# Cross-attention in one launch: all low halves of x on VectorE, another order at a change of batch, six late value units over the ramp

### What does this kernel compute?

```python
def _sdpa(q, k, v):                      # 20 heads of 32
    s = einsum('bhqd,bhkd->bhqk', q, k) / sqrt(32)
    return einsum('bhqk,bhkd->bhqd', softmax(s, axis=-1), v)

# hidden_states x: (32, 512, 640); context: (32, 77, 1024); all float32
residual = hidden_states
q = _heads(hidden_states @ to_q_w)       # 640 x 640
h_txt = _sdpa(q, _heads(ctx @ to_k_w), _heads(ctx @ to_v_w))   # 1024 x 640 each
out = _merge(h_txt) @ to_out_w + to_out_b + residual
```

### What was edited?

Every low half of x is made on VectorE; GpSimd makes none, and one semaphore counts them instead of two. On VectorE, in the phases in which x changes batch, the copy of q goes ahead of two transposes, a low half goes ahead of the maxima, and the split of the value sums (`W`) goes ahead of the second maxima (`H`); on ScalarE the copy of the value sums (`K`) goes ahead of `X14`. The first four phases get tables of their own. Six value units are late instead of four: units 2 and 3 of the last block but one and the four of the last. `F0` stays ahead of the ramp, `F1 F2` are in phase 0, `F3 F4` in phase 1, `F5` in phase 2.

```diff
--- before.py
+++ after.py
@@ -65,26 +65,34 @@
     return [[(word[0], int(word[1:] or 0)) for word in step.split()] for step in steps]
 
 
-TENSOR = orders("S V Q2 O-8 Q3 O-7 F1 F2",
-                "S V O-8 Q2 O-7 F3 Q3",
+TENSOR = orders("S V Q2 O-8 Q3 O-7",
+                "S V O-8 Q2 O-7 Q3",
                 "S V Q2 O-8 Q3 O-7",
                 "S V Q2 O-8 Q3 O-7",
                 "S V Q2 O-8 Q3 O-7")
-SCALAR = orders("K U V S0 S1 S2 S3 S4 S5 S6 F1 S7 F2",
-                "K U V S0 S1 S2 S3 S4 F3 X5 X6 X7 X8 X9 S5 S6 S7 D2",
+SCALAR = orders("K U V S0 S1 S2 S3 S4 S5 S6 S7",
+                "K U V S0 S1 S2 S3 S4 X5 X6 X7 X8 X9 S5 S6 S7 D2",
                 "K U V S0 S1 S2 S3 S4 S5 S6 S7",
                 "K U V S0 S1 S2 S3 S4 S5 S6 S7 X10 X11 X12 X13",
-                "X14 K U V S0 S1 S2 S3 S4 S5 S6 S7 D3")
+                "K X14 U V S0 S1 S2 S3 S4 S5 S6 S7 D3")
 VECTOR = orders("P-9 M H W Z-9 R0 R1 T0 R2 T1 Q2 R3 T2 R4 T3 P-8 R5 T4 Z-8 R6 T5 Y5 Q3 R7 T6 Y6 T7 Y7",
-                "P-7 M H W Z-7 R0 Y8 R1 T0 P-6 R2 T1 Z-6 R3 T2 Y9 R4 T3 Q2 T4 L5 L7 L9 P-5 R5 R6 T5 R7 T6 Q3 T7",
+                "P-7 M H W Z-7 R0 Y8 R1 T0 P-6 R2 T1 Z-6 R3 T2 Y9 R4 T3 Q2 T4 L5 L6 L7 L8 L9 P-5 R5 R6 T5 R7 Q3 T6 T7",
                 "M H W Z-5 R0 R1 T0 R2 T1 Q2 R3 T2 R4 T3 P-4 R5 T4 Z-4 R6 T5 Y10 Q3 R7 T6 Y11 T7",
-                "P-3 M H W Z-3 R0 R1 T0 Y12 R2 T1 Q2 R3 T2 R4 T3 P-2 R5 T4 Z-2 R6 T5 Y13 Q3 R7 T6 L10 T7 L12",
-                "P-1 Z-1 Y14 M L14 H W R0 R1 T0 R2 T1 Q2 R3 T2 R4 T3 P0 R5 T4 R6 T5 Q3 R7 T6 T7 Z0")
-POOL = orders("W N0 N1 N2 N3 N4 N5 N6 N7 F1 F2",
-              "W N0 N1 N2 N3 N4 L6 L8 N5 N6 N7 F3",
-              "W N0 N1 N2 N3 N4 N5 N6 N7",
-              "W N0 N1 N2 N3 N4 N5 N6 N7 L11 L13",
-              "W N0 N1 N2 N3 N4 N5 N6 N7")
+                "P-3 M H W Z-3 R0 R1 T0 Y12 R2 T1 Q2 R3 T2 R4 T3 P-2 R5 T4 Z-2 R6 T5 Y13 Q3 R7 T6 L10 T7 L11 L12",
+                "P-1 Z-1 Y14 L13 M L14 W H R0 R1 T0 R2 T1 Q2 R3 T2 R4 T3 P0 R5 T4 R6 T5 Q3 R7 T6 T7 Z0")
+POOL = orders("W N0 N1 N2 N3 N4 N5 N6 N7", "W N0 N1 N2 N3 N4 N5 N6 N7", "W N0 N1 N2 N3 N4 N5 N6 N7",
+              "W N0 N1 N2 N3 N4 N5 N6 N7", "W N0 N1 N2 N3 N4 N5 N6 N7")
+TENSOR_FIRST = orders("S Q2 Q3 F1 F2", "S Q2 F3 F4 Q3", "S V Q2 Q3 F5", "S V Q2 Q3")
+SCALAR_FIRST = orders("S0 S1 S2 S3 S4 S5 S6 F1 S7 F2",
+                      "S0 S1 S2 S3 S4 F3 X5 X6 X7 X8 X9 F4 S5 S6 S7 D2",
+                      "K U V S0 S1 S2 S3 S4 S5 S6 S7 F5",
+                      "K U V S0 S1 S2 S3 S4 S5 S6 S7 X10 X11 X12 X13")
+VECTOR_FIRST = orders("M H R0 R1 T0 R2 T1 Q2 R3 T2 Q3 R4 T3 R5 T4 R6 T5 Y5 R7 T6 Y6 T7 Y7",
+                      "M H R0 Y8 R1 T0 R2 T1 Q2 R3 T2 Y9 R4 T3 T4 L5 L6 L7 L8 L9 R5 R6 T5 R7 Q3 T6 T7",
+                      "M H W R0 R1 T0 R2 T1 Q2 R3 T2 R4 T3 Q3 R5 T4 R6 T5 R7 T6 T7 Y10 Y11",
+                      "M H W R0 R1 T0 Y12 R2 T1 Q2 R3 T2 R4 T3 Q3 R5 T4 R6 T5 Y13 R7 T6 L10 T7 L11 L12")
+POOL_FIRST = orders("N0 N1 N2 N3 N4 N5 N6 F1 N7 F2", "N0 N1 N2 N3 N4 F3 F4 N5 N6 N7", "W N0 N1 N2 N3 N4 N5 N6 N7 F5",
+                    "W N0 N1 N2 N3 N4 N5 N6 N7")
 SYNC = orders("A C1 B", "A G-2 B", "A B", "A C2 B", "A G-1 B")
 TENSOR_END = orders("O152 V156 V157 O153 E158 O154 E159 O155 O156 O157 O158 O159")[0]
 VECTOR_LAST = orders("P-1 Z-1 M H W R0 R1 T0 P0 R2 T1 R3 T2 R4 T3 P1 R5 T4 R6 T5 P2 R7 T6 T7")[0]
@@ -182,13 +190,24 @@
         flat = ctx_t[j % 2][:, :, :, :].rearrange("p a k t -> p (a k t)")[:, 0:2 * KC * LAST]
         return flat.rearrange("p (a k t) -> p a k t", a=2, k=KC)
 
+    LATE_UNITS = [(BLOCKS - 2, u) for u in (2, 3)] + [(BLOCKS - 1, u) for u in range(VU)]
+    LATE = (CC + VU) * BLOCKS - len(LATE_UNITS)
+
     def first_unit(kind, j):
 
+        if j == BLOCKS - 1 and kind == "K":
+            return LATE - CC
         if j < 2:
             return CC * j if kind == "K" else 2 * CC + VU * j
         return (CC + VU) * j + (CC if kind == "V" else 0)
 
-    LATE = first_unit("V", BLOCKS - 1)
+    def value_number(j, u):
+
+        return LATE + LATE_UNITS.index((j, u)) if (j, u) in LATE_UNITS else first_unit("V", j) + u
+
+    def early_units(j):
+
+        return [u for u in range(VU) if (j, u) not in LATE_UNITS]
 
     def bank_of(n):
 
...
@@ -303,7 +322,7 @@
                                  ACT.Copy, scale=SCALE).then_inc(unit_copied, 1)
 
         def value_out(j, u, late_bank=None):
-            n, rows = first_unit("V", j) + u, v_units(j)[u][1]
+            n, rows = value_number(j, u), v_units(j)[u][1]
             source = bank_of(n) if n < LATE else late_bank
             act.wait_ge(unit_done, n + 1)
             act.wait_ge(unit_stored[n % OUTS], DMA * (n // OUTS))
...
@@ -449,7 +468,7 @@
             keys(j)
             if j < BLOCKS - 1:
                 values(j)
-        return lambda u, late_bank: value_unit(BLOCKS - 1, u, late_bank)
+        return lambda i, late_bank: value_unit(*LATE_UNITS[i], late_bank)
 
     return {"sync": sync, "gpsimd": gpsimd, "scalar": scalar, "vector": vector, "tensor": tensor,
             "unit_done": unit_done, "unit_copied": unit_copied, "wait_stored": wait_stored,
...
@@ -557,13 +575,18 @@
             row, column = divmod(2 * (2 * (t // 2) + h - 2) + t % 2, QT)
             return neg_second[:, 2 + row, column:column + 1]
 
-        def steps(order, k):
+        def steps(order, k, first=None):
 
             m, r = divmod(k, CC)
-            for kind, off in (VECTOR_LAST if order is VECTOR and k == PHASES - 1 else order[r]):
-                if kind in "QF" or kind == "O":
-                    index = off if kind == "F" else 2 * k + off
-                    valid = m == 0 if kind == "F" else 0 <= index < GROUPS
+            table = order[r]
+            if k < len(TENSOR_FIRST) and order is not SYNC:
+                table = first[k]
+            elif order is VECTOR and k == PHASES - 1:
+                table = VECTOR_LAST
+            for kind, off in table:
+                if kind in "QO":
+                    index = 2 * k + off
+                    valid = 0 <= index < GROUPS
                 elif kind in "PZYXL":
                     index = 2 * CC * m + off
                     valid = 0 <= index < GROUPS
...
@@ -658,7 +681,7 @@
                         if k >= 1:
                             read_probs(2 * k - 2)
                             read_probs(2 * k - 1)
-                        if k == 3:
+                        if k == CC:
                             project["wait_stored"](sp, project["units"])
                         if k == PHASES - 1:
                             sp.wait_ge(q_done, GROUPS)
@@ -700,21 +723,12 @@
                 nc.gpsimd.tensor_tensor(o_t[b % 2][:, 1, g, :], pv_raw, o_t[b % 2][:, 0, g, :].bitcast(F32),
                                         ALU.subtract).then_inc(ot_low_first, 1)
 
-            def xt_low_part(b, c):
-                pool.wait_ge(xt_high, CC * b + c + 1)
-                nc.gpsimd.tensor_tensor(x_t[:, 1, c, :], x_turned[b % XT][:, c, :], x_t[:, 0, c, :].bitcast(F32),
-                                        ALU.subtract).then_inc(xt_low_odd, 1)
-
-            for c in (1, 3):
-                xt_low_part(0, c)
             for k in range(PHASES):
-                for kind, index in steps(POOL, k):
+                for kind, index in steps(POOL, k, POOL_FIRST):
                     if kind == "N":
                         normalise(2 * k + index // QT, index % QT)
                     elif kind == "W":
                         ot_low_part(2 * k - 4)
-                    elif kind == "L":
-                        xt_low_part(*divmod(index, CC))
                     elif kind == "F":
                         late_store(index)
             ot_low_part(GROUPS - 4)
@@ -743,10 +757,10 @@
 
             def copy_values(n):
                 act.wait_ge(pv_done, n + 1)
+                if n > 0:
+                    act.wait_ge(ot_low_first, n // 2)
                 if n == 0:
-                    project["wait_stored"](act, project["units"])
-                else:
-                    act.wait_ge(ot_low_first, n // 2)
+                    project["wait_stored"](act, project["units"] - 1)
                 nc.scalar.activation(pv_raw, bank_of("V", n)[:, :], ACT.Copy).then_inc(pv_copied, 1)
 
             def ot_high_part(n, source):
...
@@ -854,6 +868,8 @@
             def turn_x(b, c):
                 if c == 0:
                     dve.wait_ge(x_loaded, DMA * (P // SQ) * (b + 1))
+                if b == 2 and c == 0:
+                    dve.wait_ge(project["unit_done"], project["units"])
                 if b >= XT:
                     dve.wait_ge(out_turned, CC * (b - XT) + c + 1)
                 nc.vector.transpose(x_turned[b % XT][:, c, :].rearrange("p (n q) -> p n q", q=SQ),
@@ -862,7 +878,7 @@
             def xt_low_part(b, c):
                 dve.wait_ge(xt_high, CC * b + c + 1)
                 nc.vector.tensor_tensor(x_t[:, 1, c, :], x_turned[b % XT][:, c, :], x_t[:, 0, c, :].bitcast(F32),
```

(29 more changed lines are left out.)

### What does the profiler show before the change?

How to read it: one execution, slowest core, us unless ns; L and a number is a source line. 1 busy time by engine, 2 the same in 40 slices (tenths; PEclk the granted TensorE clock), 3 DMA queues, 4 the chain that set the end, 5 groups by cost and what they waited for, 6 DMA issues and landing times.

```text
span 1775.9 us, 38827 instructions
## 1 busy us (share of the span) xinstructions
PE 1727.6 (97%) x13536; PEld 1369.4 (77%) x13536; DVE 1260.9 (71%) x2459; ACT 1081.8 (61%) x5676; POOL 699.0 (39%) x878
## 2 busy tenths in 40 slices
PE   7999999799999999999999999999999999999998
PEld 7999998567777777777777777777777777777776
DVE  5322122678888888888888888888888888888874
ACT  4322112667676767676766767676767676766762
POOL 0111112444444444444444444443544444444441
PEclk9999999989999999999999999999999999999999
DMA  9543112679898989898979797979798979797964
GB/s 223 162 115 103 62 46 68 184 197 225 221 226 218 234 216 238 213 238 218 236 208 241 212 235 211 239 214 238 207 244 205 246 204 245 208 244 209 240 179 111
DMA packets 310768, 354.43 MB, mean 200 GB/s; under 512 B 40328, under 2 KB 195142, under 8 KB 310574
## 3 DMA queue, kind: packets, MB, share of 16 engines
q1 hardware_dynamic: 239758, 298.05, 63.3%
q10 hardware_dynamic: 66528, 41.30, 10.7%
q0 software_dynamic: 4288, 12.62, 2.1%
HBM read 173.07 MB, written 178.81 MB: 198 GB/s over the span
## 4 chain that ended last, share of the span: by engine, by line
PE 75%; DVE 12%; ACT 8%; issue 2%; DMA 1%; SPq 1%; POOL 0%; DVEq 0%; ACTq 0%; POOLq 0%
PE p_ring L1043 26%; PE p_ring L957 22%; PE p_scores L966 7%; PE p_bank L430 7%; ACT probs L739 7%; PE p_bank L411 6%; PE p_ring L1000 6%; DVE x_t L864 3%; DVE turned L829 2%; DVE neg_first L806 1%; DVE out_blocks L881 1%; DVE x_turned L859 1%; DVE x_turned L873 1%; ACT o_t L758 1%; DVE neg_second L809 1%
## 5 line engine op out<-in xcount | busy, mean ns | idle before, releaser
L693 POOL TENSOR_TENSOR probs<-probs,rsum 128x308 f32<-128x308 f32 x640 | 446.8, 700 | 405.1 <-DVE rsum L821 400.3
L957 PE MATMUL p_ring<-x_t,wq_split 128*128 128x512 f32 x2400 | 591.6, 398 | 12.5 <-ACT kv_out L750 5.7
L957 PEld LDWEIGHTS p_ring<-x_t,wq_split 128*128 128x128 f32 x2400 | 448.2, 190 | 169.1 <-ACT kv_out L750 59.6
L1043 PE MATMUL p_ring<-o_t,wo_split 128*128 128x512 f32 x2400 | 573.5, 391 | 2.6 <-DVE o_t L845 2.6
L1043 PEld LDWEIGHTS p_ring<-o_t,wo_split 128*128 128x128 f32 x2400 | 447.9, 188 | 115.2 <-ACT kv_out L750 14.3
L739 ACT ACTIVATE probs<-p_scores,neg_first 128x77 f32<-128x77 f32 x1280 | 393.9, 365 | 18.4 <-DVE neg_second L809 18.4
L739 ACT ACTIVATE probs<-p_scores,neg_second 128x77 f32<-128x77 f32 x1280 | 401.8, 448 | 0.0
L829 DVE STREAM_TRANSPOSE turned<-probs 128x384 f32<-128x384 f32 x640 | 355.4, 555 | 30.7 <-POOL probs L693 29.8
L739 ACT ACTIVATION_READ_ACCUMULATOR probs<-p_scores,neg_second 128x1 f32 x1280 | 375.2, 331 | 0.0
L739 ACT ACTIVATION_READ_ACCUMULATOR probs<-p_scores,neg_first 128x1 f32 x1280 | 316.3, 247 | 0.0
L750 ACT ACTIVATE kv_out<-p_ring 128x512 f32<-128x512 f32 x79 | 46.9, 594 | 365.9 <-PE p_ring L1000 358.8
(11 more groups left out here) (46 smaller groups left out, 1276.0 us busy)
## 6 DMA issues: line engine op xcount, KB each, us to landing
p_scratch<-turned SPq DMA_DIRECT2D x158, 768.0 KB, 5.3
probs_t<-p_scratch SPq DMA_DIRECT2D x316, 256.0 KB
out<-out_blocks SPq DMA_DIRECT2D x126, 320.0 KB, 6.3
x_raw<-in_x ACTq DMA_DIRECT2D x124, 320.0 KB, 7.3
probs_t<-p_scratch SPq DMA_DIRECT2D x158, 104.0 KB
ctx_raw<-in_ctx SPq DMA_DIRECT2D x32, 256.0 KB, 7.6
k_sb<-k_scratch SPq DMA_DIRECT2D x32, 192.5 KB, 6.3
v_sb<-v_scratch SPq DMA_DIRECT2D x158, 38.5 KB
```

What stands on the lines that cost most here:

```text
L693: nc.gpsimd.tensor_tensor(heads_of(t), heads_of(t), rsum[:, n % 2, t, :].unsqueeze(2).to_broadcast([P, HG, N_TXT]), ALU.mult).then_inc(pro ...
L957: last = nc.tensor.matmul(bank_of("Q", n)[:, :], wq_s[:, w, c, g * P:(g + 1) * P], x_t[:, a, c, :], start=c == 0 and i == 0, stop=c == CC ...
L1043: last = nc.tensor.matmul(bank_of("O", n)[:, :], wo_s[:, w, c, k * P:(k + 1) * P], o_t[b % 2][:, o, c, :], start=c == 0 and i == 0, stop=c ...
```

### How fast was the old version?

| | |
|---|---|
| time, median of three | 1777.72 us (1776.17 to 1778.12) |
| profiled execution: time, span | 1777.74 us, 1775.9 us |
| busy: TensorE, VectorE, ScalarE, GpSimd | 97%, 71%, 61%, 39% |
| mean granted TensorE clock | 0.992 |
| context part, TensorE alone | to about 285 us |
| first scores | 299.33 us |
| one value unit on TensorE in the ramp | 24 products, 3.67 us |
| 409 to 1600 us: TensorE busy | 1180.74 of 1191.00 us |
| TensorE clock and busy, 327 to 341 us | 0.76, 9.35 of 14 us |
| TensorE clock and busy, 355 to 373 us | 0.75, 15.99 of 18 us |

### What was expected?

The prediction took TensorE to bound the kernel from about 300 us on. Its terms, 19 us in the rounds plus 7 and 3 us in the ramp, sum to 29 us, so 1777.7 becomes 1749 us; range 1738 to 1764.

### Faster or slower?

Change in run time: -2.3%.

The kernel after takes 1737.44 us (median of four, 1735.86 to 1738.13), the kernel before 1777.92 us in the same comparison: ratio 0.9773, 95% interval 0.9756 to 0.979.

What follows compares the result with a forecast made beforehand.

Steps and rivals of the forecast that it cites:

- TensorE as the bound: From about 300 us on, TensorE bounds the kernel: two groups a phase, five phases (two batches) a round.
- the places of the loss: Positions 4, 1 and 2 of the round, where x changes batch, lose 0.8, 0.5 and 0.6 us, together 1.9 us.
- The low halves as the likely cause: On VectorE a low half takes 1.44 us in the median, 0.68 at its fastest, because GpSimd subtracts at the same time.
- both order effects: At batch changes, early copy of q starts split scores at once; output projection no longer waits behind second maxima; no sizes.
- The step that failed first: Steady rounds: 1.3 of the 1.9 us lost a round come back, in 15 rounds 19 us.
- The step that failed second: Ramp: two more late value units give 7 us, filled gaps and undisturbed halves another 3 us.
- The two more late units: Ramp: two value units, 3.67 us each, fall into gaps of 4.65 and 3.96 us, giving 7 us.
- the other 3 us: Ramp: query projection (6.03 us) and scores (3.52 us) ran at reduced clock; filled gaps and undisturbed halves return 3 us.
- Strongest way to the other side: VectorE's queue becomes the bound: rounds lose 0.7 us, ramp returns 4, about 1784 us; chance of slower 0.03.

### Why the time fell by 40.5 us, and why 29 were forecast

**Main cause.** The kernel is bound by TensorE, and the time fell because TensorE hardly waits any more, where x changes batch, for the low halves of x, for the split of the value sums and for the copy of q, and because value units (parts of the context's value projection that were put off) fill its idle time in the ramp, the first four phases. Three parts carry the 40.5 us. Moving all low halves of x to VectorE alone took the kernel from 1777.6 (the kernel before, measured beside it) to 1761.75 us. The ramp's own tables with six late value units took it further to 1750.95 us. The order at a change of batch took it to 1737.44 us. In the profiled spans, 24.4 us of 40.4 come after the ramp, where a round of five phases, two batches, went from 90.04 to 88.37 us, and 16 us ahead of that.

**TensorE as the bound, and the places of the loss.** Right. The forecast read losses of 0.8, 0.5 and 0.6 us in three of five phases off the distances of the scores, 1.9 us a round. After the change those phases take 17.84, 17.63 and 17.64 us: 1.67 of the 1.9 us are gone.

**The low halves as the likely cause.** The mechanism is shown, its share was too large. The forecast held that VectorE's subtractions take twice their time while GpSimd subtracts, so that moving GpSimd's part over costs VectorE nothing. In the kernel before three low halves took 3.76 us beside GpSimd, of which these are the two rows (VectorE, GpSimd):

```profile
962.49 3.76 DVE L864 TENSOR_TENSOR x_t<-x_raw,x_t 128x512 fp32r<-128x512 f32 x3
...
962.09 3.00 POOL L705 TENSOR_TENSOR x_t<-x_raw,x_t 128x512 fp32r<-128x512 f32 x2 [0.27 <-ACT x_t L768]
```

After the change five take 3.06 us. With GpSimd made to subtract beside them into unused columns they took 4.69 us, a round grew from 88.37 to 91.03 us and the kernel to 1775.57 us, though nobody waited for GpSimd's result. That agrees with the Trainium skill, SBUF — State Buffer, section Who interferes with whom, which says that a VectorE instruction with two SBUF inputs contends with a GpSimd instruction that reads SBUF. In the two rows above the five shared halves lasted 4.16 us from the first start to the last end. GpSimd's two took 2.51 us where VectorE stood idle, so an estimate for one engine after the other is 2.51 and three fifths of 3.06, or 4.3 us: working side by side gained next to nothing. But the low halves alone brought a round only from 90.04 to 89.30 us, 0.74 of the 1.67 us. They repaired the phase in which the first queries of the odd batch are projected (18.10 to 17.63 us), where TensorE's weight loads waited 0.41 us for VectorE's second half, and left the change to the even batch at 18.40 us.

**The order.** Undoing the order alone, with everything else as after, gave 1750.95 us and a round of 89.31 us; so the order is worth 0.94 us a round, more than the low halves. The forecast named both order effects without sizing them. The larger: the output projection waited for the split of the value sums, which stood on VectorE behind a reduction of 0.79 us. With that one swap undone the phase took 18.43 instead of 17.84 us and the kernel 1744.84 us. What is left, 0.37 us, is the scores that came in two halves: with the copy of q ahead of the transpose the phase takes 17.63 instead of 18.01 us. Moving ScalarE's copy of the value sums forward gained nothing while the split stayed late, since the output projection waited for the split anyway (0.34 us in the row of that kernel).

**The step that failed first: 1.3 of 1.9 us a round returned, 19 us in all.** That was a discount without a row behind it. The measured term is 1.67 us a round and 24.4 us to the end, 5.4 of the 11.4 us that the forecast lacks against the profiled spans. The phases without a wait stood in the trace before at 17.63 us, VectorE was idle for over a quarter of the span, and four of the five phases of a round have that length after the change (17.63 or 17.64 us). The fifth takes 17.84: there a single low half on VectorE still takes 1.23 us beside GpSimd's split of the value sums, and the weight loads wait 0.3 us for it (two rows of one such phase, and the wait of the loads from 500 to 1500 us):

```profile
628.79 1.23 DVE L880 TENSOR_TENSOR x_t<-x_turned,x_t 128x512 fp32r<-128x512 f32 x1
628.18 1.29 POOL L723 TENSOR_TENSOR o_t<-kv_out,o_t 128x512 fp32r<-128x512 f32 x1 [6.31 <-ACT o_t L772]
PEld p_ring L971 <- DVE x_t L880: 3.2, 11, 0.3
```

**The step that failed second: 10 us in the ramp.** It measured 16. The two more late units were put at 7 us, and that held: with four of them instead of six the kernel took 1745.56 us, so they are worth 8.1 (6.8 by the start of phase 5 in the profiles). The term that was too small is the other 3 us, for filled gaps and undisturbed halves: 9 us stand in its place. Phase 5 starts at 392.1 us in the kernel before, at 387.0 with the low halves alone moved, at 382.9 with the new tables and four late units, and at 376.1 with all of the change. Besides the TensorE time moved into a gap of 4.65 us, the gap's after-effect went: the projection behind it ran 6.03 us at a granted clock of 0.57, near the lower of the clock's two levels (1.2 of 2.4 GHz), and runs 3.60 us at 1.00 now that a value unit of 3.69 us stands ahead of it. That much the forecast had. Its sum has no line for three waits that stood in the trace before:

```profile
PE p_ring L957 <- ACT kv_out L750: 2.5, 2, 1.5
PE p_ring L957 <- POOL x_t L705: 2.1, 1, 2.1
PE p_ring L430 <- DVE q_t L838: 2.0, 2, 1.7
```

These are TensorE's waits of the kernel before from 285 to 392 us. The second is the first query projection waiting for GpSimd's low half, which took 1.27 us against 0.69 on VectorE and stood behind a store; with the halves on VectorE alone the first scores came 4.3 us earlier (299.3 to 295.0). Half of that is the wait; the other half is the clock, which was granted at 0.84 from 288.4 to 299.3 us and was 1.00 in that stretch with the wait gone. The third fell to 0.5 us with the copy of q put forward in phase 0, which went from 18.55 to 16.63 us (18.52 with the low halves alone moved). The first row is two waits for ScalarE's copy of value sums. One, 0.97 us in phase 2, is the copy of the first sums, which waited for every late unit's store and now waits for all but the last one's. The other, 1.51 us in phase 4, is a copy that stood behind the high half of the last tile of x and now goes ahead of it. The row is gone from the waits of the kernel after.

**Slack that moved.** Not all of the ramp's idle time went. Phase 4 grew from 20.8 to 22.4 us: TensorE now reaches the scores that open it early and waits 3.85 us for the exponentials, and from these scores on the products run at a granted clock of 0.58 for 12 us. With four late units that phase took 20.9 us and phase 3 took 16.7 instead of 14.8. So by the rows the ramp's end is set by ScalarE's exponentials, and a part of what the filled gaps won went there; no run shortened the exponentials to show it.

**Strongest way to the other side.** VectorE's queue becoming the bound did not happen: its busy time fell from 1260.9 to 1249.5 us, and the trace lists no wait of TensorE's products between 500 and 1500 us. Its weight loads still wait 0.3 us a round for VectorE, as said above.

How firm the small terms are: with the same work ahead of them, the first scores came between 288.0 and 290.2 us in four kernels with six late units, so a difference of one profile ahead of the ramp is good to about 2 us. The round lengths repeat within 0.1 us.

### What carries over to other kernels?

Where one engine is the bound, read each repeating phase against the shortest of its kind. When the waits' releasers have idle time of their own, do not discount the difference without a row that says why: here 1.67 of 1.9 us a round came back. Go through every wait of the stretch that changes, small ones too; here three of about 2 us were left out of the sum. Look behind the row that seems guilty at the instruction just ahead of the releaser in its queue: one reduction of 0.79 us ahead of a split that TensorE waited for cost 0.6 us a round, and a helper engine that shares the work can cost more than it takes off.

### What did the runs show of the hardware?

Two subtractions of GpSimd (448 of 512 columns, 2.72 us together) beside five of VectorE stretched the five from 3.06 to 4.69 us. GpSimd loses too: its two halves of 512 columns took 2.51 us with VectorE idle, ahead of the ramp, and 3.00 us beside VectorE's. Both engines lose, so that five halves shared between them (three took VectorE 3.76 us) were ready later than the same five on VectorE alone (3.06 us). A single low half of the kernel after still took 1.23 us where it ran beside GpSimd's split of the value sums, which the change leaves where it was.
